# Transposes of adj's high and low parts issued apart, in a two-layer graph kernel

### What is the reference?

```python
h = relu(layernorm(x))
hW = h @ W
e = leaky_relu((hW @ a1)[:, :, None] + (hW @ a2)[:, None, :], 0.2) * adj
x = x + elu(softmax(e, axis=2) @ hW + beta * hW)   # layer 0
h = relu(layernorm(x))
x = x + (adj @ h) @ weight + bias                  # layer 1
```

### Which lines change?

The pair of transposes of each adj tile is taken apart. The high parts of tiles 0 to 3 are issued one after the other, as soon as each high part is ready; the next four staging loads follow, with the first low transpose between them, and the other three low transposes after them. In the second half the high parts keep their slots and the four low ones come behind them. High and low transposes have semaphores of their own. ScalarE's reuse of a row buffer waits for the high transpose alone, VectorE's for the low one. TensorE waits for the high transposes before the first `y`; it waits for the low ones only inside the branch that uses them, and VectorE waits for them before it overwrites their source. The flag `inexact` is computed about 85 slots sooner.

```diff
--- before.py
+++ after.py
@@ -281,16 +281,17 @@
 W_SCALES = [158, 261]
 W_HI = [175, 310]
 W_LO = [205, 466]
-LOAD_STAGE = [80, 353, 597, 642, 975, 1004, 1033, 1038]
+LOAD_STAGE = [80, 353, 597, 642, 975, 976, 1004, 1005]
 SUM_ADJ = [201, 401, 655, 825, 1045, 1062, 1093, 1110]
 SCALE_ADJ = [869, 1124]
 ADJ_HI = [889, 919, 929, 939, 1135, 1145, 1155, 1165]
 ADJ_LO = [936, 958, 984, 997, 1147, 1176, 1188, 1201]
-TURN_ADJ = [950, 979, 1008, 1042, 1205, 1234, 1268, 1293]
+TURN_ADJ = [950, 951, 952, 953, 1205, 1234, 1268, 1293]
+TURN_ADJ_LO = [980, 1006, 1007, 1008, 1319, 1320, 1321, 1322]
 SUM_LOW = [955, 972, 998, 1021, 1175, 1193, 1205, 1217]
-MOST_LOW = [1308]
-PEAK_LOW = [1311]
-INEXACT = [1325]
+MOST_LOW = [1222]
+PEAK_LOW = [1239]
+INEXACT = [1237]
 TURN_H0 = [[153, 184, 241, 283, 327, 398, 443, 473],
            [811, 837, 889, 1067, 1093, 1123, 1149, 1179]]
 
@@ -505,7 +505,8 @@
         adj_hi_ready = sem("adj_hi_ready")
         adj_lo_ready = sem("adj_lo_ready")
         low_summed = sem("low_summed")
-        adj_turned = [sem(f"adj_turned{k}") for k in range(4)]
+        adj_hi_turned = [sem(f"adj_hi_turned{k}") for k in range(4)]
+        adj_lo_turned = [sem(f"adj_lo_turned{k}") for k in range(4)]
         inexact_ready = sem("inexact_ready")
 
 
@@ -593,10 +594,13 @@
                         sp.wait_ge(low_summed, n + 1 - 4)
                     sp.dma_start(adj_stage[n % 4], adj[n * P:(n + 1) * P, :]).then_inc(stage_loaded[n % 4], 16)
                 for n in tiles_at(TURN_ADJ, time):
+                    sp.wait_ge(adj_hi_ready, n + 1)
+                    sp.dma_start_transpose(adjT_hi[:, :, n * P:(n + 1) * P], adj_rows_hi[:, n % 4, :])\
+                        .then_inc(adj_hi_turned[n % 4], 16)
+                for n in tiles_at(TURN_ADJ_LO, time):
                     sp.wait_ge(adj_lo_ready, n + 1)
-                    for rows, turned in ((adj_rows_hi, adjT_hi), (adj_rows_lo, adjT_lo)):
-                        sp.dma_start_transpose(turned[:, :, n * P:(n + 1) * P], rows[:, n % 4, :])\
-                            .then_inc(adj_turned[n % 4], 16)
+                    sp.dma_start_transpose(adjT_lo[:, :, n * P:(n + 1) * P], adj_rows_lo[:, n % 4, :])\
+                        .then_inc(adj_lo_turned[n % 4], 16)
 
             def step(b, time):
                 for n in tiles_at(STORE.of(b), time):
@@ -731,7 +735,7 @@
                 for n in tiles_at(SUM_ADJ, time):
                     act.wait_ge(stage_loaded[n % 4], 16 * (n // 4 + 1))
                     if n >= 4:
-                        act.wait_ge(adj_turned[n % 4], 32)
+                        act.wait_ge(adj_hi_turned[n % 4], 16)
                     act.activation(adj_rows_hi[:, n % 4, :], adj_stage[n % 4], ACT.Abs, accum_out=adj_sums[:, n:n + 1])\
                         .then_inc(adj_summed, 1)
                 for n in tiles_at(ADJ_HI, time):
@@ -909,6 +913,7 @@
                     dve.wait_ge(adj_hi_ready, n + 1)
                     if n >= 4:
                         dve.wait_ge(low_summed, n + 1 - 4)
+                        dve.wait_ge(adj_lo_turned[n % 4], 16)
                     dve.scalar_tensor_tensor(adj_rows_lo[:, n % 4, :], adj_stage[n % 4], adj_scales[:, n:n + 1], adj_rows_hi[:, n % 4, :],
                                              ALU.mult, ALU.subtract).then_inc(adj_lo_ready, 1)
                 for _ in tiles_at(MOST_LOW, time):
@@ -938,6 +943,10 @@
                         .then_inc(elu_ready, 1)
                 for n in tiles_at(YT_LO.of(b), time):
                     half, d = divmod(n, K)
+                    if b.first and n == 0:
+
+                        for turned in adj_lo_turned:
+                            dve.wait_ge(turned, 32)
                     dve.wait_ge(yT_hi_ready, b.count(T, n + 1))
                     dve.scalar_tensor_tensor(yT_lo[:, d, half * HALF:(half + 1) * HALF], sums[d][:, :], Y_SCALE / (TOP * H_SCALE),
                                              yT_hi[:, d, half * HALF:(half + 1) * HALF], ALU.mult, ALU.subtract)\
@@ -1036,8 +1045,8 @@
                 if low:
                     return
                 pe.wait_ge(w_split, 2)
-                for turned in adj_turned:
-                    pe.wait_ge(turned, 64)
+                for turned in adj_hi_turned:
+                    pe.wait_ge(turned, 32)
                 pe.wait_ge(inexact_ready, 1)
                 low.append(pe.value_load(inexact[0:1, 0:1], min_val=0, max_val=1))
 
@@ -1054,12 +1063,14 @@
                     last = pe.matmul(bank, stationary, moving, start=(j == 0), stop=(j == len(pairs) - 1))
                 return last
 
-            def y_terms(d, half, tiles, start=False, stop=False):
+            def y_terms(d, half, tiles, start=False, stop=False, low_turned=()):
                 cols, rows = slice(d * P, (d + 1) * P), slice(half * HALF, (half + 1) * HALF)
                 for j in tiles:
                     pe.matmul(sums[d][:, :], h1_hi[:, j, cols], adjT_hi[:, j, rows], start=(start and j == tiles[0]), stop=False)
                 if stop:
                     with pe.If(low[0] > 0):
+                        for turned in low_turned:
+                            pe.wait_ge(turned, 32)
                         for j in range(T):
                             pe.matmul(sums[d][:, :], h1_hi[:, j, cols], adjT_lo[:, j, rows], start=False, stop=False)
                 for j in tiles:
@@ -1129,7 +1140,8 @@
                         bank_free("y", b, half, d)
                     if n == 0:
                         pe.wait_ge(h1_lo_ready, b.count(T, T))
-                    y_terms(d, half, range(TH, T) if early else range(T), start=not early, stop=True).then_inc(y_done, 1)
+                    y_terms(d, half, range(TH, T) if early else range(T), start=not early, stop=True,
+                            low_turned=adj_lo_turned if b.first and n == 0 else ()).then_inc(y_done, 1)
                 for n in tiles_at(OUT.of(b), time):
                     rows = slice(n * P, (n + 1) * P)
                     bank_free("out", b, n // TH, n % TH)
```

### Where does the old version spend its time?

How to read it: one execution, slowest core, us unless ns; L and a number is a source line. 1 busy time by engine, 2 the same in 40 slices (tenths; PEclk the granted TensorE clock), 3 DMA queues, 4 the chain that set the end, 5 groups by cost and what they waited for, 6 DMA issues and landing times.

```text
span 1857.1 us, 26217 instructions
## 1 busy us (share of the span) xinstructions
PE 1798.0 (97%) x8331; PEld 820.8 (44%) x8331; DVE 1448.2 (78%) x2461; ACT 1048.7 (56%) x1600; POOL 793.0 (43%) x648
## 2 busy tenths in 40 slices
PE   4887999999999999999999999999999999999999
PEld 1333444444444444444444444444444444444444
DVE  7988978887877878887887878877887787877342
ACT  5876664655646556564655646456564555646231
POOL 2255254543536434263443535435253543536141
PEclk9998999999999999999999999999999999999999
DMA  6987944646355462654646364462653546354301
GB/s 207 219 174 169 236 113 114 159 103 166 107 142 136 122 182 64 160 148 107 160 110 157 110 145 131 122 182 59 163 149 108 160 101 166 108 146 120 76 23 46
DMA packets 379635, 249.33 MB, mean 134 GB/s; under 512 B 313040, under 2 KB 313040, under 8 KB 379472
## 3 DMA queue, kind: packets, MB, share of 16 engines
q1 hardware_dynamic: 379472, 247.27, 52.0%
HBM read 138.15 MB, written 33.55 MB: 92 GB/s over the span
## 4 chain that ended last, share of the span: by engine, by line
PE 89%; SPq 2%; DVE 2%; issue 1%; ACT 1%; POOL 1%; DMA 0%; POOLq 0%; DVEq 0%; ACTq 0%
PE sums L1054 65%; PE sums L1060 12%; PE sums L1066 12%; SPq L598 1%; SPq L630 1%; PE s_rows L1024 1%; DVE elu L935 0%; DVE stats_of L1006 0%; DVE rows_lo L953 0%; POOL h_lo L691 0%; DVE elu L937 0%; DVE stats_of L985 0%; POOL x L684 0%; DMA adjT_lo<-yT_lo 0%; DVE shift L878 0%
## 5 line engine op out<-in xcount | busy, mean ns | idle before, releaser
L1054 PE MATMUL sums<-PT,h_hi 128*128 128x512 f16 x1792 | 533.0, 379 | 0.0
L1054 PE MATMUL sums<-PT,h_lo 128*128 128x512 f16 x896 | 339.6, 379 | 0.0
L703 POOL TENSOR_TENSOR h_lo<-h,h_hi 128x512 f16<-128x512 f32 x128 | 166.5, 1302 | 398.6 <-ACT h_hi L812 398.6
L684 POOL TENSOR_TENSOR x<-x,elu 128x512 f32<-128x512 f32 x124 | 166.1, 1345 | 362.0 <-DVE elu L937 189.6
L1054 PEld LDWEIGHTS sums<-PT,h_hi 128*128 128x128 f16 x1792 | 175.2, 98 | 211.6 <-issue 1.1
L1060 PE MATMUL sums<-adjT_hi,h_hi 128*128 128x512 f16 x1024 | 244.1, 380 | 11.3 <-issue 10.3
L1066 PE MATMUL sums<-adjT_hi,h_lo 128*128 128x512 f16 x1024 | 243.9, 380 | 0.0
L691 POOL TENSOR_TENSOR h_lo<-h,h_hi 128x512 f16<-128x512 f32 x128 | 168.7, 1320 | 115.9 <-ACT h_hi L797 115.9
L1054 PE MATMUL sums<-w_hi,yT_hi 128*128 128x512 f16 x512 | 194.0, 379 | 0.0
L1054 PE MATMUL sums<-w_lo,yT_hi 128*128 128x512 f16 x512 | 194.0, 379 | 0.0
L1054 PE MATMUL sums<-w_hi,yT_lo 128*128 128x512 f16 x512 | 194.0, 379 | 0.0
(11 more groups left out here) (131 smaller groups left out, 2909.6 us busy)
## 6 DMA issues: line engine op xcount, KB each, us to landing
adj_in<-in_adj_dram SPq DMA_DIRECT2D x128, 512.0 KB, 4.0
x<-in_x_dram SPq DMA_DIRECT2D x124, 256.0 KB, 3.2
out_dram<-x SPq DMA_DIRECT2D x124, 256.0 KB, 2.5
x_in<-in_x_dram SPq DMA_DIRECT2D x120, 256.0 KB, 3.5
h_hi<-in_adj_dram SPq DMA_DIRECT2D x4, 512.0 KB, 4.8
PT<-rows_hi SPq DMA_TRANSPOSE x128, 3.5
PT<-rows_lo SPq DMA_TRANSPOSE x128, 3.3
h_lo<-in_adj_dram SPq DMA_DIRECT2D x4, 512.0 KB, 5.2
```

The costliest lines, as they stand in the source:

```text
L684: pool.tensor_tensor(x1_of(b, n), x1_of(b, n), elu[:, n % 2, :], ALU.add).then_inc(x1_ready, 1)
L703: pool.tensor_tensor(h0_lo[:, b.parity, n, :], h0_of(b, n), h0_hi[:, b.parity, n, :], ALU.subtract)\
L1054: last = pe.matmul(bank, stationary, moving, start=(j == 0), stop=(j == len(pairs) - 1))
```

### What were the times without the change?

| | before |
| --- | --- |
| median of 3 runs | 1859.46 us |
| the profiled execution's own time | 1858.93 us |
| its span in the trace | 1857.1 us |
| TensorE matmuls, busy | 1798.0 us (97%) |
| VectorE, busy | 1448.2 us (78%) |
| ScalarE, busy | 1048.7 us (56%) |
| GpSimd, busy | 793.0 us (43%) |
| TensorE's share of the chain that ended last | 89% |

### What was predicted before the run?

TensorE's start, idle some 10 us until adj's last low transpose, was taken as the only place to gain: 8.3 to 11 us at y, less 2 to 3 us, leaves about 7 us, so 1852.5 us, 1848 to 1859.

### What happened to the run time?

New time over old: 0.9969, so close to no change.

| | before | after |
| --- | --- | --- |
| median of 8 runs each, same comparison | 1860.8 us | 1855.2 us |
| lowest to highest | 1857.54 to 1863.06 us | 1852.49 to 1856.59 us |
| the profiled execution's own time | 1858.93 us | 1853.33 us |
| its span | 1857.1 us | 1851.5 us |

The ratio is 0.9969, with a 95% interval of 0.9961 to 0.9978: 5.6 us, or 0.3%, are gained. The forecast was 1852.5 us, from 1848 to 1859.

The account below looks back on a forecast made before the run.

Parts of the forecast that it names:

- The step on the first half: Start, first four adj tiles: TensorE's 3.0 us wait for a turned h0 ends some 3 to 4 us sooner.
- The step that failed: Before the first y: the high transposes of adj land at about 140 us; the last low one landed at 150.2.
- The limit named after it: At the y sums: first halves run ahead of h1's last low part, ready at 151.6 us; gain 8.3 to 11 us.
- The deduction at batch 2: At batch 2's attention, 243.5 us: transposes without slack and busy VectorE take off 2 to 3 us, leaving about 7 us.
- The way to a slower time: Earlier flag: VectorE stands behind batch 1's attention sums, TensorE idles at 243 us, ending near 1865 us; chance of slower 0.06.

Follow-up runs that it names:

- the run without idle: The changed kernel with three loads (two x tiles for batch 2, one adj tile for batch 1) put behind the high transposes; 1852.5 us, ratio 0.9964 to before.

### Why was the prediction right, and where its terms were off?

**The main cause.** TensorE's one long idle before the first sums with adj ended with the last low-part transpose, though the low parts are all zero and never read. After the change it ends with the last high-part transpose, and the first `y` starts at 144.4 us instead of 151.4. As far as the runs can tell, that is the whole gain of 5.6 us: with the full change, but TensorE waiting for the low transposes too, the first `y` started at 151.7 us and the kernel took 1.0003 times the time of before (0.9993 to 1.0012).

**What of the change brings it.** Two things together: not waiting for the low parts, and issuing the second half's low transposes behind its high ones. The split wait alone, with the queue in its old order, moved the first `y` by 2.3 us only and the ratio to 0.9987. The new order alone, with the low parts still waited for, brought nothing (the 1.0003 above). With the wait split and the second half's order added the ratio was 0.9969, the same as with everything. On top of these two the new order of the first four tiles and the earlier flag add nothing that can be measured.

**The step on the first half was right in mechanism and without effect on the time.** The prediction said that TensorE's 3.0 us wait for a turned h0 would end 3 to 4 us sooner. In the profile after the change it is gone, and the fourth attention sum of batch 1 began about 3.7 us sooner (119.9 instead of 123.6 us); with the flag late, or the low transposes waited for, a wait of 2.4 us was left and ended 2.7 to 2.9 us sooner. (The prediction also has the first low transposes gone from in front of the last two staging loads of adj; three stood there, and one still does.) But the attention of batch 1 ended at 141.0 us against 140.8 before: TensorE waited 3.1 us for a result of VectorE (`s`) and 1.2 us for a bank that VectorE empties, and its granted clock from 130 to 140 us was 0.66 where it was 1.00 before. Nor was the end of this attention the limit: with the flag late it ended at 138.2 us, and the first `y` started no sooner, at 145.2 us, behind the transposes. In the queue, the last pair of high transposes started 2.1 us sooner than with the second half alone reordered, and left at the same time.

**The step that failed: the high parts landing at 140 us.** They landed at about 143 us. The prediction counted the low transposes taken out of the queue, but not three loads, together 1 MB, that stay among the four high ones. The start of the last high transpose came out as the prediction's working has it: 145.95 us before, less the three low ones that stood among the high ones (1.31, 1.38 and 3.37 us; the prediction speaks of four, but the fourth stood behind), less the 3 to 4 us by which the second half was to start sooner (3.8 measured), is about 136 us, and it started at 135.9. What was mis-sized is the time from there to landing: behind the loads the last two took 6.0 us to leave the queue and landed 6.8 to 7.2 us after their start. With the loads moved behind them all four left in 5.4 us, landed within 3.7 us, and the first `y` started at 140.0 us. This shows the hold-up directly. The Trainium skill says in "DMA: Bandwidth & Descriptors", Queues, rings and completion order, that on each DMA engine descriptors are consumed in ring order; the runs agree: 7.2 us behind loads, 3.7 us without.

**The limit named after it was therefore not met.** The prediction had the first halves of `y` done ahead of the last low part of h1, and took the gain up to there as 159.9 - 151.6 = 8.3 us or more. In the changed kernel the first halves end at 153.2 us, after that part (150.4 us), so the gain at this point is 159.9 - 153.2 = 6.7 us. Only with the three loads moved did TensorE reach the limit, and it waited 3.16 us there.

**The deduction at batch 2 came out smaller, and is not firmly there.** 2 to 3 us were taken off because the transposes for batch 2's attention had no slack. The profile after has a wait of 1.66 us at that place. But with the flag late, and with the first half and the flag as before and only the second half reordered, the same place was reached about 1 us sooner (237.7 and 237.4 against 238.6 us) without any wait, and the kernel took as long. In these two profiles the gain at the end of the first halves of `y`, 5.8 and 6.1 us, is still whole at batch 2 (243.5 - 237.7 and 243.5 - 237.4). So the 1.66 us belong to one profile and can't be counted as a cost of the change. That the forecast came near is in part luck: 8.3 to 11 us at `y` was too much, 2 to 3 us of deduction was too much, and the two offset each other, with about 7 us forecast and 5.6 us measured.

**The way to a slower time did not open.** The prediction feared that VectorE, computing the flag sooner, would stand behind TensorE's attention sums. The flag was computed at 132.9 us instead of 142.5, and VectorE did not stand idle for it.

### What carries over to other kernels?

Find the transfer that ends a long wait, ask whether its data is read at all on this path, and move both the wait and the place in the queue: here the wait alone brought 2.3 us of the 7 at the first `y`, and the order alone nothing. When transfers are reordered, look at what else stays between those that are waited for; three loads that could go behind them cost 4.4 us at the first `y` here, though how much of that reaches the end was not told apart. A head start early in a queue can be lost at what stands further back, as the 2.1 us were here, so follow it to the last transfer before booking it.

### What did the runs show of the hardware?

- The time that a transpose takes to leave the queue grew with what was issued just ahead of it: 1.24 to 1.31 us mostly, 4.76 us for the last high one behind three loads, and 1.31 us for the same one with the loads moved. With no loads among them four transposes of 256 KB landed in 2.9 to 3.7 us, about as long as a load of x, also 256 KB (3.3 us in the median after the change).
- Idle cost TensorE more than the idle here. After it the first halves of `y` took 8.8 us (144.42 to 153.18), and 8.5 us before the change (151.37 to 159.91); with no idle ahead of them they took 7.1 us (139.98 to 147.05). The granted clock from 140 to 150 us was 0.83 after the change and 1.00 in the run without idle: a part of them ran at 1.2 GHz and not at 2.4. The rows of the two runs, after the change first (window, its length, busy us of TensorE, its weight loads, VectorE, ScalarE and GpSimd, then the clock, the DMA share and GB/s):

```profile
140.00:150.00 10.00, 6.62 (x24) 2.52 (x23) 8.85 (x13) 9.45 (x15) 7.62 (x8) 0.83 1.01 208
140.00:150.00 10.00, 7.05 (x33) 3.00 (x31) 8.78 (x15) 9.84 (x14) 8.89 (x8) 1.00 0.98 231
```

- Reading a flag into TensorE's sequencer took 0.49 us in four of the eight profiles and 0.92 to 0.97 us in the other four; why is open.
